# A three-layer field-interaction kernel on one core: x0 turned by VectorE, grams in pairs of half height, 17 VectorE banks, and two of seven pair matmuls as three fp32r passes

## What was changed

- x0 of the next group is transposed in 32x32 blocks by VectorE straight into `x0_g` (eight operations a group), where TensorE and ScalarE did it through PSUM; only group 0 keeps the old way.
- Grams are done for two tiles at a time, and each as two matmuls of 64 contraction rows and 164 columns, the upper rows into `ps_tail`, the lower into the bank of the pair matmuls, `ps_x1`.
- Tile 0 of a group has 4 V and 6 S banks instead of 5 and 5 (17 V banks a group instead of 18), so GpSimd adds 15 times a group instead of 14. The ring `scaled` has 6 places instead of 7, `x2_k` 6 instead of 8.
- The first two of seven pair matmuls become three fp32r passes each. ScalarE rounds the product (`prod_high`), GpSimd takes the rest (`prod_low`, placed in its queue by `LOW_AT`), and the weights are split once at the start.
- The pair matmuls stand behind banks 22 to 32 instead of 20 to 32.

```diff
@@ -24,8 +24,8 @@
 TG = -(-GB // SH)
 LAST_ROWS = (GB - (TG - 1) * SH) * M
 
-READERS = ("SVSVSVSVSV", "SVSSVSSVSV")
-OWNER = "".join(READERS[j % 2] for j in range(DG))
+READERS = ("SVSSVSSVSV", "SVSSVSSVSV", "SVSVSVSVSV", "SVSSVSSVSV")
+OWNER = "".join(READERS)
 RANK = [OWNER[:q].count(OWNER[q]) for q in range(NQ)]
 V_AT = [OWNER[:NB * j].count("V") for j in range(DG + 1)]
 S_AT = [OWNER[:NB * j].count("S") for j in range(DG + 1)]
@@ -36,12 +36,13 @@
 HT = NT // 2
 HB = B // 2
 
+QUAD = 32
 SLOTS = 4
 PR = 4
 XR = 2
 NJ = 3
-SR = 7
-X2R = 8
+SR = 6
+X2R = 6
 GR = 4
 WARM_UP = 4
 AHEAD = 5
...
@@ -53,18 +54,21 @@
 SELW = SH * P + SH * ROWS
 
 PROD_Q = (15, 17, 19, 21, 23, 25, 27)
-PAIR_Q = tuple(q + 5 for q in PROD_Q)
+PAIR_Q = (22, 24, 26, 28, 29, 30, 32)
+MIX = 2
+HIGH_Q = (16, 18)
+LOW_AT = ((1, 5), (2, 2))
 FIRST_Q = 12
 X1_HIGH_Q, X1_LOW_Q, Z0_Q = 33, 34, 38
 REDUCE_Q = 6
 
 TURN = HALF
-X0B_Q = [12 if g == TURN + 1 else 8 for g in range(G)]
-GRAM = [((3, DG * g - 2), (13, DG * g - 1), (23, DG * g), (34, DG * g + 1)) for g in range(G)]
-GRAM[0] = ((23, 0), (34, 1))
-GRAM[TURN] = ((3, HT - 2), (10, HT - 1))
-GRAM[TURN + 1] = ((1, HT), (4, HT + 1), (7, HT + 2), (16, HT + 3), (23, HT + 4), (34, HT + 5))
-LAYER3_Q, LAYER3_STEPS = 13, 27
+X0G_Q = (20, 22, 24, 26, 28, 29, 30, 31)
+GRAM = [((2, 2 * g - 2), (12, 2 * g - 1)) for g in range(G)]
+GRAM[0] = ()
+GRAM[TURN] = ((2, HT // 2 - 2), (10, HT // 2 - 1))
+GRAM[G - 1] = (*GRAM[G - 1], (33, NT // 2 - 2))
+LAYER3_Q, LAYER3_STEPS = 15, 25
 IN_SBUF = (0, TURN + 1, TURN + 2)
 IN_PSUM = tuple(L for L in range(G) if L not in IN_SBUF)
 MLP1_Q, MLP2_Q, MLP3_Q = ((3, 6), (13, 16)), (22, 24), 30
...
@@ -74,7 +78,11 @@
 ND = 16
 O1, O2 = F1 // P, F2 // P
 GM = M + 1
-GW = KB * GM
+XW = 2 * QUAD
+NQD = P // QUAD
+TURNS = 2 * NQD
+RB = KB // 2
+GW = RB * GM
 
 F32 = mybir.dt.float32
 F32R = mybir.dt.float32r
...
@@ -303,6 +324,15 @@
                 if t == 0 and L:
                     pe.wait_ge(x1l_ready, L)
                     pe.wait_ge(z0_ready, L)
+                    if L > 1:
+                        pe.wait_ge(gram_ready, (L - 1) * DG)
+                if L and t < MIX:
+                    hs = slice(t * H, (t + 1) * H)
+                    pe.wait_ge(prodl_ready, (L - 1) * MIX + t + 1)
+                    pe.matmul(ps_x1[:], pairs_hi[:, hs], prod_hi[:, t, :], start=(t == 0), stop=False)
+                    pe.matmul(ps_x1[:], pairs_lo[:, hs], prod_hi[:, t, :], start=False, stop=False)
+                    pe.matmul(ps_x1[:], pairs_hi[:, hs], prod_lo[:, t, :], start=False, stop=False).then_inc(pair_mm, 1)
+                    return
                 pe.wait_ge(prod_ready, L * NPAIR + t + 1)
                 pe.matmul(ps_x1[:], pairs[:, t * H:(t + 1) * H], prod[:, t % PR, :],
                           start=(t == 0), stop=(t == NPAIR - 1)).then_inc(pair_mm, 1)
...
@@ -325,27 +355,27 @@
                 pe.matmul(y[:], hi, k1_lo[:, ks], start=False, stop=False)
                 pe.matmul(y[:], lo, k1_hi[:, ks], start=False, stop=True).then_inc(full, 1)
 
-            def gram_block(n, x0_groups):
-                g, k = n // DG, n % DG
-                pe.wait_ge(x2_ready, n + 1)
+            def gram_pair(p):
+                g = 2 * p // DG
+                pe.wait_ge(x2_ready, 2 * p + 2)
                 pe.wait_ge(blocks_in[g % 2], 16 * KB * (g // 2 + 1))
-                pe.wait_ge(x0g_ready, x0_groups)
-                if n:
-                    pe.wait_ge(gram_ready, n)
-                pe.matmul(ps_tail[:, 0:GW], x2_k[:, n % X2R, :], blocks[:, g % 2, k, :],
-                          start=True, stop=True).then_inc(gram_full, 1)
-
-            def x0_blocks(g, grams):
-                if g < 2:
-                    pe.wait_ge(x0_copied, g + 1)
-                else:
-                    pe.wait_ge(x0m_in, 16 * SH * (g - 1))
-                if g:
-                    pe.wait_ge(x0g_ready, g)
-                if grams:
-                    pe.wait_ge(gram_ready, grams)
+                pe.wait_ge(x0g_ready, 1)
+                pe.wait_ge(z0_ready, min(g + 2, G))
+                if p:
+                    pe.wait_ge(gram_ready, 2 * p)
+                for n in (2 * p, 2 * p + 1):
+                    own = slice(n % 2 * GW, (n % 2 + 1) * GW)
+                    for r, dst in enumerate(gram_banks(p)):
+                        rows = slice(r * P // 2, (r + 1) * P // 2)
+                        ins = pe.matmul(dst[:, own], x2_k[rows, n % X2R, :], blocks[rows, g % 2, n % DG, :],
+                                        start=True, stop=True)
+                        if n % 2:
+                            ins.then_inc(gram_full, 1)
+
+            def x0_blocks():
+                pe.wait_ge(x0_copied, 1)
                 for k in range(DG):
-                    ins = pe.transpose(ps_tail[:, k * M:(k + 1) * M], x0_t[0:M, g % 2, k * P:(k + 1) * P], ident[0:M, 0:M])
+                    ins = pe.transpose(ps_tail[:, k * M:(k + 1) * M], x0_t[0:M, 0, k * P:(k + 1) * P], ident[0:M, 0:M])
                 ins.then_inc(x0g_full, 1)
 
             def layer3(h, m0, m1):
...
@@ -415,22 +445,17 @@
             pe.wait_ge(first_copied, 1)
             for t in range(NPAIR):
                 pair_matmul(0, t)
-            x0_blocks(0, 0)
+            x0_blocks()
             for g in range(G):
-                x0_groups = g + 1
                 for q in range(NQ):
                     bank(g, q)
                     if g == 0 and q == PICK_Q:
                         pick_x0(1, ps_z)
                     if g + 1 < G and q in PAIR_Q:
                         pair_matmul(g + 1, PAIR_Q.index(q))
-                    if g + 1 < G and q == X0B_Q[g]:
-                        x0_blocks(g + 1, grams)
-                        x0_groups = g + 2
                     for at, n in GRAM[g]:
                         if at == q:
-                            gram_block(n, x0_groups)
-                            grams = n + 1
+                            gram_pair(n)
...
@@ -510,7 +536,9 @@
                     dve.wait_ge(second_in[t % SLOTS], 16 * (L * turns + t // SLOTS))
                 elif t:
                     dve.wait_ge(second_picked, t)
-                if t >= PR:
+                if t >= PR and L and t - PR < MIX:
+                    dve.wait_ge(prodl_ready, (L - 1) * MIX + t - PR + 1)
+                elif t >= PR:
                     dve.wait_ge(pair_mm, L * NPAIR + t - PR + 1)
                 elif L:
                     dve.wait_ge(pair_mm, L * NPAIR)
@@ -518,6 +546,23 @@
                 dve.tensor_tensor(prod[:, t % PR, :], src, ps_z[0:ROWS, :] if L in IN_PSUM else first[:],
                                   ALU.mult).then_inc(prod_ready, 1)
 
+            def x0_turn(g, i):
+                half, i = i // NQD, i % NQD
+                if g == 1:
+                    dve.wait_ge(x0_copied, 2)
+                else:
+                    dve.wait_ge(x0m_in, 16 * SH * (g - 1))
+                    dve.wait_ge(x0r_in, 16 * SH * (g - 1))
+                if g >= GR:
+                    dve.wait_ge(mac_done, (g - GR + 1) * NV * MB)
+                    dve.wait_ge(scaled_ready, (g - GR + 1) * NS)
+                    dve.wait_ge(blocks_in[g % 2], 16 * KB * (g // 2 - 1))
+                k0 = g % GR * DG
+                rows = slice(half * QUAD, (half + 1) * QUAD)
+                src = x0_t[rows, g % 2, :].rearrange("m (k i c) -> m k i c", k=DG, c=QUAD)[:, :, i, :]
+                dst = x0_g[i * QUAD:(i + 1) * QUAD, k0:k0 + DG, half * QUAD:(half + 1) * QUAD]
+                dve.transpose(dst, src).then_inc(x0g_ready, 1)
+
             def x1_low(L):
                 dve.wait_ge(x1h_ready, L + 1)
                 dve.tensor_tensor(x1_lo[:, L % XR, :], ps_x1[:], x1_hi[:, L % XR, :].bitcast(F32),
...
@@ -535,10 +580,15 @@
             dve.memset(blocks[:], 0.0).then_inc(blocks_zeroed, 1)
             dve.wait_ge(pairs_in, 16 * 2)
             dve.tensor_tensor(pairs[:], pairs[:], pairs_b, ALU.add).then_inc(pairs_ready, 1)
+            dve.wait_ge(pairs_ready, 1)
+            dve.tensor_copy(pairs_hi[:], pairs[:, 0:MIX * H]).then_inc(pairs_halved, 1)
+            dve.wait_ge(pairs_halved, 1)
+            dve.tensor_tensor(pairs_lo[:], pairs[:, 0:MIX * H], pairs_hi[:].bitcast(F32),
+                              ALU.subtract).then_inc(pairs_halved, 1)
             dve.wait_ge(blocks_zeroed, 1)
...
@@ -552,7 +602,7 @@
             for c in range(CHUNKS_FIRST + len(CHUNK_AT), CHUNKS):
                 k1_low(c)
             for g in range(G):
-                dve.wait_ge(x0g_ready, g + 1)
+                dve.wait_ge(x0g_ready, 1 + g * TURNS)
                 for q in range(NQ):
                     if OWNER[q] == "V":
                         macs(g, q)
@@ -560,6 +610,8 @@
                         product(g + 1, PROD_Q.index(q))
                     if q % NB == REDUCE_Q and g * DG + q // NB > 0:
                         reduce_x2(g * DG + q // NB - 1)
```

(120 more changed lines are left out.)

## What the kernel has to compute

```python
B, M, D = (512, 40, 16)          # rows, fields, numbers of an embedding; 128 outputs in each layer
x = x0
for k in (k0, k1, k2):           # k: 128 x H x 40
    x = jnp.einsum('bhd,bmd,ohm->bod', x, x0, k)
    outputs.append(jnp.sum(x, axis=-1))
z = jnp.concatenate(outputs, axis=1)
h = jnp.concatenate([z, dense_ctx], axis=1)
h = jnp.maximum(h @ W_top1 + b_top1, 0.0)
h = jnp.maximum(h @ W_top2 + b_top2, 0.0)
y = h @ W_top3
```

## Where the time went without the edit

| what | value |
|---|---|
| time, median of 3 runs | 687.15 us (686.4 to 688.61) |
| the profiled execution | 686.53 us, span 684.4 us |
| granted TensorE clock, whole span | 1.00 |
| TensorE busy | 661.9 us, 97% |
| VectorE, ScalarE, GpSimd busy | 529.6 us (77%), 444.2 us (65%), 465.7 us (68%) |
| the chain that ended last | TensorE 96%, DMA 2%, VectorE 1%, ScalarE 1% |
| TensorE waiting after the start (the view of waits) | at most 1.6 us for any one releaser |
| two groups, from a pair matmul at 241.77 us to the same one at 315.40 us of the chain | 73.63 us |
| from one fp32r pass of 512 columns to the next | 0.233 us |
| one gram of 328 columns, start to the bank's matmul behind it included | 0.56 us more than without it |
| the four x0 transposes of a group | 0.56 us more than without them |
| third layer of the last half, 80 records (40 matmuls) | 17.50 us |

### One profiled run, no edit

How to read it: one execution, slowest core, us unless ns; L and a number is a source line. 1 busy time by engine, 2 the same in 40 slices (tenths; PEclk the granted TensorE clock), 3 DMA queues, 4 the chain that set the end, 5 groups by cost and what they waited for, 6 DMA issues and landing times.

```text
span 684.4 us, 10304 instructions
## 1 busy us (share of the span) xinstructions
PE 661.9 (97%) x2644; PEld 486.8 (71%) x2644; DVE 529.6 (77%) x1376; ACT 444.2 (65%) x1537; POOL 465.7 (68%) x406
## 2 busy tenths in 40 slices
PE   0999999999999999999899999999999999999998
PEld 0576767677777777676677776777777776767776
DVE  2578988988888989898864567888889898989910
ACT  1285857777777778685743554777777786858811
POOL 6787877878687868686753465686868685536610
DMA  7132255332313121322213002223131222210000
GB/s 238 48 97 52 74 168 167 96 86 52 89 50 91 47 67 47 69 70 55 75 50 89 2 17 51 75 52 90 49 92 42 57 61 60 71 42 2 0 1 0
DMA packets 54897, 45.20 MB, mean 66 GB/s; under 512 B 35264, under 2 KB 37944, under 8 KB 54584
## 3 DMA queue, kind: packets, MB, share of 16 engines
q1 hardware_dynamic: 48659, 39.74, 21.0%
q0 software_dynamic: 5632, 1.33, 2.2%
q10 hardware_dynamic: 549, 3.48, 1.5%
HBM read 9.31 MB, written 0.00 MB: 14 GB/s over the span
## 4 chain that ended last, share of the span: by engine, by line
PE 96%; DMA 2%; DVE 1%; ACT 1%; issue 0%; ACTq 0%
PE ps_y L324 22%; PE ps_y L325 22%; PE ps_y L326 22%; PE ps_x L307 14%; PE ps_tail L335 5%; PE ps_z L355 5%; DMA gram<-k 2%; PE ps_y L408 1%; PE ps_tail L348 1%; PE ps_y L292 1%; PE ps_y L468 1%; PE ps_z L393 1%; PE ps_z L366 0%; PE ps_z L361 0%; DVE sums L488 0%; PE ps_z L400 0%
## 5 line engine op out<-in xcount | busy, mean ns | idle before, releaser
L488 DVE SCALAR_TENSOR_TENSOR sums<-ps_y,x_g,sums 128x128 f32<-128x128 f32 x1152 | 319.6, 346 | 105.0 <-PE ps_y L326 96.6
L760 POOL TENSOR_TENSOR sums<-sums,scaled 128x512 f32<-128x512 f32 x224 | 289.3, 1292 | 140.5 <-ACT scaled L594 127.3
L594 ACT ACTIVATE scaled<-ps_y,x_g 128x128 f32<-128x128 f32 x896 | 254.0, 387 | 105.4 <-PE ps_y L326 105.4
L324 PE MATMUL ps_y<-k_hi,x_hi 128*128 128x512 f32 x640 | 315.2, 493 | 1.0 <-DVE x_lo L523 1.0
L325 PE MATMUL ps_y<-k_lo,x_hi 128*128 128x512 f32 x640 | 253.6, 396 | 0.0
L326 PE MATMUL ps_y<-k_hi,x_lo 128*128 128x512 f32 x640 | 252.1, 394 | 0.0
L728 POOL DMA_INDIRECT rows_in<-table,idx x176 | 175.6, 997 | 43.9 <-issue 35.8
L594 ACT ACTIVATE sums<-ps_y,x_g 128x128 f32<-128x128 f32 x512 | 146.6, 372 | 77.7 <-PE ps_y L326 76.8
L324 PEld LDWEIGHTS ps_y<-k_hi,x_hi 128*128 128x128 f32 x640 | 120.2, 188 | 52.3 <-issue 20.5
L325 PEld LDWEIGHTS ps_y<-k_lo,x_hi 128*128 128x128 f32 x640 | 120.6, 188 | 48.3 <-issue 22.9
L326 PEld LDWEIGHTS ps_y<-k_hi,x_lo 128*128 128x128 f32 x640 | 120.5, 188 | 29.5
(11 more groups left out here) (69 smaller groups left out, 158.2 us busy)
## 6 DMA issues: line engine op xcount, KB each, us to landing
second<-x_t SPq DMA_DIRECT2D x108, 240.0 KB, 3.3
first<-x_t SPq DMA_DIRECT2D x45, 80.0 KB
rows_in<-table,idx POOLq DMA_INDIRECT x176, 2.4
gram<-k ACTq DMA_DIRECT2D x1, 2560.0 KB, 13.3
k_sb<-k SPq DMA_DIRECT2D x1, 2560.0 KB, 10.3
x_t<-x_t SPq DMA_DIRECT2D x28, 80.0 KB
blocks<-x_g SPq DMA_DIRECT2D x128, 10.0 KB
x_t<-rows_in SPq DMA_DIRECT2D x28, 27.5 KB
```

The source lines that it names most:

```text
L324: pe.matmul(y[:], hi, k1_hi[:, ks], start=True, stop=False)
L488: dve.scalar_tensor_tensor(out=acc, in0=y, scalar=s, in1=acc, op0=ALU.mult, op1=ALU.add).then_inc(mac_done, 1)
L594: ins = act.activation(dst[:, i * H:(i + 1) * H], ps_y[q % YR][:, i * H:(i + 1) * H], ACT.Copy, scale=x0_g[:, g % GR * DG + j, n * MB + i: ...
L760: pool.tensor_tensor(dst, dst, scaled[:, add % SR, :], ALU.add).then_inc(pool_added, 1)
```

## A guess before measuring

TensorE bounds the kernel before; then a loop through GpSimd's queue was to set 41.5 us a group instead of 36.8. About 12 times 4.5 us, or 54, with about 5 won elsewhere, gave +49: 736 us, range 714 to 752.

## Measured

Run time went up by 10.0%.

The changed kernel takes 755.94 us as the median of 4 runs (754.75 to 756.49), the kernel before in the same comparison 686.77 us. The ratio is 1.100, with a 95% interval of 1.0974 to 1.1026. The profiled execution has a span of 753.8 us and a mean granted clock of 0.952, where before it was 1.00.

A forecast was written before the change was run, and what follows sets the result against it.

The forecast's parts named there:

- GpSimd closes a loop of 41.5 us a group: From TensorE's second pair matmul through bank 33 and GpSimd's queue to the second low half: 11.3, 1.4 and 28.8 us, instead of 36.8.
- TensorE stands still for 6 us of each such group: In a group of 41.5 us, TensorE was to idle 6 us, as its second pair matmul awaits GpSimd's second low half.
- Where the loop binds: In group 0, from there to group 7, and from 9 to 13: about 12 times 4.5 us, or 54.
- TensorE wins 5 us where the loop doesn't bind: With the third layer's work, and once the gathers have ended, the time is TensorE's own and about 5 us are won.
- stays below that pace: VectorE, with eight transposes for one bank less, was estimated to stay below TensorE's own pace of 34.8 to 35.9 us a group.
- TensorE's savings: Per group about 0.56 us of x0 transposes, twice 0.16 from split pair matmuls, up to half of 2.2 us of grams.
- The other side: GpSimd's low halves are ready before TensorE asks, so only TensorE's savings count: about 668 us; chance of faster 0.12.

## Looking back

### Why the prediction had the cause right and the size wrong

**The main cause.** The kernel is 69 us slower because TensorE's second pair matmul of each group must wait for GpSimd's second low half (what is left of a product once ScalarE's rounded part is taken off), and GpSimd's queue can only reach that low half 28.7 us after bank 33 of the group before has been scaled. That bank in turn stands behind the second pair matmul in TensorE's order, so the three engines close a loop. With the first low half one add earlier in the same queue, the second one add and two gathers earlier, and no work taken away, the kernel took 697.0 us instead of 755.9; with the two pair matmuls in fp32 again and all else of the change kept, 681.1. The profile of the changed kernel names it: 49.1 us of TensorE waiting for `prod_lo`.

**That GpSimd closes a loop of 41.5 us a group: right.** The prediction added TensorE's 11.3 us from the second pair matmul to the end of bank 33, 1.4 us for ScalarE, and 28.8 us of GpSimd's queue. Those groups of the changed kernel in which TensorE's clock came back in time took 41.52 to 41.58 us, and with TensorE's idle time filled by passes that compute nothing they took 41.60 to 41.66. GpSimd's part was 28.7 us, TensorE's and ScalarE's together 12.8. The group follows the queue, too: with an add of 1.4 and two gathers of 2.5 us less ahead of the second low half, a group took 37.7 us.

**That TensorE stands still for 6 us of each such group: wrong in size.** Its waits in groups 1 to 7 were 3.3 to 3.7 us. With the idle time filled, and the clock at 1.00, twenty filling passes of 0.233 us and the waits that were left come to 5.2 us; what is missing from that in the changed kernel is mostly time in which TensorE worked slowly, as told below.

**Where the loop binds: right.** It binds up to group 7 and again from 9 to 13, and not from 7 to 9, where TensorE has the third layer's matmuls (it still waited 0.61 and 1.67 us for the low halves in group 8): the changed kernel is 47.3 us late behind bank 24 of group 7, 45.1 in group 9, 65.8 in group 13.

**The time of 736 us, 714 to 752: wrong, about half of it by a term that was left out.** The sum took TensorE's passes behind the wait to be as fast as ahead of it. They were not. The granted clock was 1.00 ahead of the waits; TensorE then stood idle for 2.67 us and, two banks later, again for 0.66; and the passes between and behind took 0.43 us each instead of 0.233, at a granted clock of 0.50. The Trainium skill, in the page TensorE: Matmul & The Clock Gate, section What's actually happening, has the clock at one of two levels, 1.2 or 2.4 GHz, by how busy the array has been of late; this trace agrees, with 0.50 and 1.00. Where the low clock lasted into the 11.3 us of the loop, the group took 43.7 us instead of 41.5. That was so in four of the first seven periods, and one later period took 43.2, together about 10 us. With ten passes that compute nothing ahead of each wait, 51 us of work more, the clock stayed at 1.00 in those groups and the kernel took 747.0 us instead of 755.9, which shows that it was the clock. (About 2 of these 9 us came from group 0, where nothing was filled and the clock was back early all the same.) Why the low clock reaches behind the second wait in every other group, and not in all, the runs don't settle. With this term alone the sum would have been 746 us, still inside the range; the two errors below carried it out.

**That TensorE wins 5 us where the loop doesn't bind: wrong.** Such stretches were 1.5 us slower in sum instead (2.1 us won from group 7 to 9; 0.3 lost from 13 to 14; 3.3 lost from there to the end). Two things were misread. First, by TensorE alone a group would have taken 34.8 to 35.9 us, but that VectorE "stays below that pace" didn't hold: with no split at all a group took 36.6 us, with TensorE waiting once in a group for VectorE to free a bank. Second, behind the last bank the eight small matmuls of the first network layer's dense part and the eight behind them took 6.8 us (717.13 to 723.94) instead of 4.0 (651.00 to 655.00), with a wait of 1.1 us for VectorE and a mean granted clock of 0.76, where before it was 1.00. The split has no part in that: with all pair matmuls in fp32 again it was 37.4 us from the start of the last bank to the end, as in the changed kernel, and 34.9 before the change.

**What TensorE's savings were worth.** TensorE no longer does the transposes, so their 0.56 us left its work whole. The paired grams gave 0.16 us for two tiles, and not half of their 1.12. TensorE's timeline of the changed kernel:

```profile
292.52 0.39 PE L356 MATMUL ps_y<-k_hi,x_lo 128*128 128x512 f32 x1
292.84 0.40 PE L370 MATMUL ps_tail<-blocks,x_k 64*128 64x164 f32 x1
292.85 0.40 PE L370 MATMUL ps_x<-blocks,x_k 64*128 64x164 f32 x1
...
293.36 0.30 PE L370 MATMUL ps_tail<-blocks,x_k 64*128 64x164 f32 x1
293.37 0.30 PE L370 MATMUL ps_x<-blocks,x_k 64*128 64x164 f32 x1
293.60 0.50 PE L354 MATMUL ps_y<-k_hi,x_hi 128*128 128x512 f32 x1
293.94 0.39 PE L355 MATMUL ps_y<-k_lo,x_hi 128*128 128x512 f32 x1
```

The upper and the lower half start 0.01 us apart, so they do run side by side, and in the middle a step comes every 0.14 us. But from 292.52 to 293.94 it is 1.42 us, 0.96 more than the 0.466 of two passes: going in takes 0.32 us and coming out 0.23 and 0.34 where each step of a bank takes 0.233, and the first step takes 0.24. The Trainium skill, TensorEngine Tiling (Array Packing), section Key Properties, says that a change of tiling mode drains the array; these gaps agree with it, and no run here separates them from other causes.

**The remainder.** 736 us stood for 49 us more than before; the trace shows 69.4. Of the 20 us between, about 10 are the clock in the loop and 6.5 the stretches in which nothing was won. The rest, about 4, lies in the loop's stretches. Group 0 was 5.6 us late, where 4.5 were forecast. For the eleven periods behind it the sum took 4.5 us each, though its own 41.5 less 36.8 is 4.7, and at full clock it was 4.75: that is close to 3 us.

**The other side.** It was held possible that the low halves would be there in time, with 668 us. From the waits, they would have had to come about 5 us earlier in each group: with the second low half 3.9 us earlier in the queue TensorE still waited 1.24 us. Even with no low half to wait for, the kernel took 681.1 us, with 36.6 us a group.

### What to carry to other kernels

Before work is given to an engine that looks idle for a third of the time, follow its queue from the last thing that it waits for to the result that is now wanted, and add the way back through the engine that wants it: if that loop is longer than the period, the period becomes the loop, however idle the engine looks. Here the order in one queue was worth 59 us with the same work. And if the loop makes TensorE wait, read the pace of its passes behind the wait before adding them up at the full clock: here waits of 2.67 us slowed them, and waits of 1.24 us did not.

### What the runs showed of the hardware

- Behind a wait of 2.64 to 2.70 us TensorE's granted clock was 0.50, 0.43 us for a pass, in ten of eleven groups of the changed kernel. Behind the shorter wait two banks later (0.66 to 0.68 us) it was still 0.50 in three of these, and back at 1.00 ahead of it in the others. A wait of 1.24 us every 37.7 us left the mean clock at 0.998. Ten passes that compute nothing, ahead of each wait, kept it at 1.00, and the kernel was 9 us faster.
- VectorE's subtraction of two SBUF tiles of 120x512 took 1.09 us in the median of 30, and up to 1.76 (one of 1.57 stood beside three adds of GpSimd), while the product of the same shape with one input in PSUM took 0.67. The Trainium skill, SBUF — State Buffer, section Who interferes with whom, says that a VectorE instruction with two SBUF inputs contends with a GpSimd instruction that reads SBUF; the numbers agree.
- A transpose of four 32x32 blocks (32x128 fp32) by VectorE took 0.30 us.
